# The last part of each sweep-1 stage: row residuals with two load buffers and one pass less, and four convolution heads moved between them

**Trace summary.** One profiled execution on the slowest core, in us unless ns is written; L12 is line 12 of the kernel. 1 busy time (PEld: TensorE's weight loads), 2 busy tenths in 40 slices (PEclk: granted clock), 3 DMA queues, 4 the chain that ended last, 5 costly groups with the idle time before them and its releaser, 6 DMA issues.

```text
span 2672.5 us, 32533 instructions; the slowest of 8 cores (2650.2 to 2672.5 us)
## 1 busy us (share of the span) xinstructions
PE 1489.2 (56%) x10400; PEld 825.2 (31%) x10400; DVE 1545.3 (58%) x2224; ACT 551.3 (21%) x768; POOL 114.4 (4%) x137
## 2 busy tenths in 40 slices
PE   0186575673764856737739514545454564647474
PEld 0032232232322322323323202333333342516161
DVE  0465566655665666566555548483838373747465
ACT  0030130210300301203003012232323232414151
POOL 0001000010010010100100000000000000000000
PEclk9998686785895877868859756777777787868786
DMA  8510400302203103012021061303030303021110
GB/s 146 102 49 0 126 32 16 126 16 63 95 0 119 40 8 134 16 47 102 9 80 47 16 172 34 105 22 110 18 106 21 103 25 103 25 85 43 68 52 32
DMA packets 75229, 168.07 MB, mean 63 GB/s; under 512 B 38080, under 2 KB 38208, under 8 KB 69952
## 3 DMA queue, kind: packets, MB, share of 16 engines
q1 hardware_dynamic: 59632, 100.98, 12.3%
q0 software_dynamic: 15440, 65.02, 8.8%
HBM read 113.55 MB, written 67.11 MB: 68 GB/s over the span
## 4 chain that ended last, share of the span: by engine, by line
PE 37%; DVE 33%; DMA 13%; issue 11%; ACT 4%; DVEq 1%; SPq 1%; ACTq 0%; POOLq 0%
DVE s_cv L277 9%; DVE s_zb L956 8%; PE PS L426 8%; PE PS L505 4%; PE PS L533 4%; PE PS L832 3%; PE PS L562 3%; DMA s_xb<-x 3%; PE PS L881 2%; PE PS L836 2%; PE PS L884 2%; PE PS L989 2%; PE PS L594 2%; PE PS L992 2%; DMA s_wq<-wqkv 2%
## 5 line engine op out<-in xcount | busy, mean ns | idle before, releaser
L426 PE MATMUL PS<-s_xnfm,s_wq 128*128 128x512 bf16 x1536 | 366.7, 397 | 50.0 <-ACT s_qk L448 47.9
L277 DVE SCALAR_TENSOR_TENSOR s_cv<-s_vh,s_cw,s_cv 128x512 bf16<-128x512 bf16 x384 | 298.3, 777 | 41.4 <-DVE s_cv L277 1.4
L852 DVE RECIPROCAL s_rr<-PS 128x512 f32<-128x512 f32 x64 | 214.9, 3357 | 113.9 <-PE PS L836 113.7
L899 ACT ACTIVATE s_er<-PS,s_con 128x768 bf16<-128x768 f32 (+5 forms) x256 | 226.7, 889 | 150.7 <-PE PS L884 150.2
L881 PE MATMUL PS<-s_q,s_kr 128*128 128x128 bf16 x1288 | 185.6, 230 | 107.7 <-DMA s_q<-q_sp 101.2
L426 PEld LDWEIGHTS PS<-s_xnfm,s_wq 128*128 128x128 bf16 x1536 | 151.9, 101 | 261.8 <-issue 102.9
L956 DVE RECIPROCAL s_zb<-s_zb 128x1024 f32<-128x1024 f32 x32 | 209.6, 6551 | 36.8 <-ACT s_zb L951 36.8
L448 ACT CAST s_vh<-PS 128x512 bf16<-128x512 f32 x64 | 37.5, 587 | 819.4 <-PE PS L426 819.4
L884 PE MATMUL PS<-s_id,s_mlog 128*128 128x128 bf16 x1288 | 186.4, 230 | 0.0
L562 PE MATMUL PS<-s_xr,s_wv 128*128 128x512 bf16 x512 | 139.8, 439 | 61.4 <-DVE s_rg L571 44.4
L881 PEld LDWEIGHTS PS<-s_q,s_kr 128*128 128x128 bf16 x1288 | 132.6, 103 | 114.1 <-issue 112.0
(11 more groups left out here) (100 smaller groups left out, 1928.3 us busy)
## 6 DMA issues: line engine op xcount, KB each, us to landing
s_xa<-x SPq DMA_DIRECT2D x32, 512.0 KB, 4.4
s_xb<-x SPq DMA_DIRECT2D x32, 512.0 KB, 4.2
p_sp<-s_p POOLq DMA_DIRECT2D x32, 512.0 KB, 4.9
s_p<-p_sp SPq DMA_DIRECT2D x32, 512.0 KB, 7.4
y<-s_p SPq DMA_DIRECT2D x32, 512.0 KB, 3.6
q_sp<-s_qk POOLq DMA_DIRECT2D x8, 1024.0 KB, 4.2
k_sp<-s_qk POOLq DMA_DIRECT2D x8, 1024.0 KB, 4.2
vt_sp<-s_vt POOLq DMA_DIRECT2D x8, 1024.0 KB, 8.1
```

The lines of the kernel that those rows point to most:

```text
L277: cinc(e.scalar_tensor_tensor(s1_cv[:, ch, :], src, s_cw[:, ch, j:j + 1], s1_cv[:, ch, :], ALU.mult, ALU.add))
L426: last = e.matmul(bank(bsel, 0, 512), s1_wq[:, kc, 128 * m:128 * (m + 1)], s1_xnfm[:, kc, 1:513], start=(kc == 0), stop=(kc == 7), skip_gr ...
L852: cinc(e.reciprocal(s2_rr[:, 512 * half:512 * half + 512], PS[:, 512 * (6 + half): 512 * (6 + half) + 512]))
L899: return e.activation(s2_er[:, eslot, 0:128 * n], src, AF.Exp, bias=s_con[:, 0:1], scale=s_con[:, 1:2])
```

**Starting point.**

| | before |
|---|---|
| time, median of 2 runs | 2674.37 us (2673.12 to 2675.62) |
| profiled execution: time / span of its slowest core | 2674.25 us / 2672.5 us |
| spans of the eight cores | 2650.2 to 2672.5 us |
| TensorE matmul busy | 1489.2 us (56%) |
| VectorE busy | 1545.3 us (58%) |
| ScalarE busy | 551.3 us (21%) |
| mean granted TensorE clock, core 5 | 0.774 of full speed |

**Task.**

```python
xn = layernorm(x)                                  # over the 1024 channels, no scale or shift
# L0_attn_ref(xn) = xn + ripple(xn);  ripple: 8 heads of 128
q, k, v = split(xn @ Wqkv)
tele = softmax over 14 earlier positions (0, 1, 2, 4, ... 4096 back) of q.k, times v
conv = depthwise causal convolution of v, 7 taps per channel
fq, fk = elu(q) + 1, elu(k) + 1
low  = fq @ (sum fk v) / (fq . sum fk + 1e-6)
ripple = (tele + conv + low) @ Wo
# L0_ffn_ref(xn): xr, xk are mixes of xn and xn one row before
ffn = sigmoid(xr @ W_r.T) * (square(relu(xk @ W_k.T)) @ W_v.T)
y = x + xn + ripple + ffn                          # x is [8, 4096, 1024] float32
```

**Modification.**

- Heads 4 to 7 of the convolution leave their four places and stand in the row loop, one after each row tile. The spill of the convolution moves behind the loop.
- x is loaded into two buffers in turn. The second, `s1_xb2`, lies over the first four heads of `s1_qk`, whose spill the load waits for; the next stage's writes of q wait for the last row tile.
- The row tiles' transposes and loads wait for the tile two before, not for the one before.
- x + (x - mu)·rs becomes x·(1 + rs) - mu·rs: one pass and the PSUM add in place of three passes. The two factors are made beside the normalization, two one-column instructions per row tile.

```diff
+    qk_off = st1["off"]
     s1_qk = a1("s1_qk", [128, H, 512], BF16)
+    s1_xb2 = nc.alloc_sbuf_tensor_at("s1_xb2", [128, C], F32, offset=qk_off)
...
-                cinc(e.reciprocal(s1_st[:, 16 + 4 * pp + rt:17 + 4 * pp + rt], s1_st[:, 4 + rt:5 + rt]))
+                cinc(e.reciprocal(rs, s1_st[:, 4 + rt:5 + rt]))
                 cwt(e)
-                return e.tensor_scalar(s1_xnb[:, rt, :], s1_xnb[:, rt, :],
...
+                cinc(e.tensor_scalar(s1_xnb[:, rt, :], s1_xnb[:, rt, :], mu, rs,
+                                     ALU.subtract, ALU.mult))
+                cinc(e.tensor_tensor(mu, mu, rs, ALU.mult))
+                cwt(e)
+                return e.tensor_scalar(rs, rs, 1.0, None, ALU.add)
...
                 extra = [("d_q", 16 * st), ("d_k", 16 * st),
-                         ("dve", fk_scr_done[st - 1] if st > 0 else 0)]
+                         ("dve", fk_scr_done[st - 1] if st > 0 else 0),
+                         ("dve", pas_last[st - 1] if st > 0 else 0)]
...
-            if m == 3:
-                emit_conv_head(st, 4)
-            if m == 7:
-                emit_conv_head(st, 5)
...
-        emit_conv_head(st, 6)
...
-        emit_conv_head(st, 7)
-        W("gpsimd", (lambda st: lambda e: e.dma_start(out=cv_sp[st], in_=s1_cv[:]))(st),
...
+            xbuf = s1_xb if rt % 2 == 0 else s1_xb2
...
-            wts = [("dve", ffn_tt[7]), ("dve", pdone), ("pe", kv_pe[st])]
+            wts = [("dve", ffn_tt[7]), ("pe", kv_pe[st]),
+                   ("dve", pas_arr[rt - 2] if rt >= 2 else prev_pas)]
...
-                waits=[("dve", pdone), ("d_xb0", 16 * g)], inc="d_xb0", amt=16)
...
+            lwts = [("d_xb0" if rt % 2 == 0 else "d_xb1", 16 * (g // 2))]
+            lwts.append(("dve", pas_arr[rt - 2] if rt >= 2 else prev_pas))
+            if rt == 1:
+                lwts.append(("d_k", 16 * (st + 1)))
+                lwts.append(("dve", fk_scr_done[st]))
...
-                cinc(e.tensor_scalar(s1_p[:, rt % 2, :], s1_xb[:],
...
-                                     ALU.subtract, ALU.mult))
-                cwt(e)
-                cinc(e.tensor_tensor(s1_p[:, rt % 2, :], s1_p[:, rt % 2, :], s1_xb[:], ALU.add))
+                cinc(e.tensor_scalar(s1_p[:, rt % 2, :], xbuf[:],
+                                     s1_st[:, 16 + 4 * pp + rt:17 + 4 * pp + rt],
                                      s1_st[:, 8 + 4 * pp + rt:9 + 4 * pp + rt],
+                                     ALU.mult, ALU.subtract))
                 cwt(e)
                 return e.tensor_tensor(s1_p[:, rt % 2, :], s1_p[:, rt % 2, :],
                                        PSb[:, 1024 * (5 + slot): 1024 * (5 + slot) + 1024], ALU.add)
...
+            emit_conv_head(st, 4 + rt)
...
+        W("gpsimd", (lambda st: lambda e: e.dma_start(out=cv_sp[st], in_=s1_cv[:]))(st),
+          waits=[("dve", convh_done[st][7]), ("d_cv", 16 * st)], inc="d_cv", amt=16)
```

More of the change, by code:

```diff
@@ L333, in ln2_fn @@
             def ln2_fn(e, sl=sl, rt=rt, pp=pp):
-                cinc(e.reciprocal(s1_st[:, 16 + 4 * pp + rt:17 + 4 * pp + rt], s1_st[:, 4 + rt:5 + rt]))
+                mu = s1_st[:, 8 + 4 * pp + rt:9 + 4 * pp + rt]
+                rs = s1_st[:, 16 + 4 * pp + rt:17 + 4 * pp + rt]
+                cinc(e.reciprocal(rs, s1_st[:, 4 + rt:5 + rt]))
                 cwt(e)
-                return e.tensor_scalar(s1_xnb[:, rt, :], s1_xnb[:, rt, :],
-                                       s1_st[:, 8 + 4 * pp + rt:9 + 4 * pp + rt],
-                                       s1_st[:, 16 + 4 * pp + rt:17 + 4 * pp + rt],
-                                       ALU.subtract, ALU.mult)
+                cinc(e.tensor_scalar(s1_xnb[:, rt, :], s1_xnb[:, rt, :], mu, rs,
[3 more added lines that the diff above has]
+                return e.tensor_scalar(rs, rs, 1.0, None, ALU.add)
             W("vector", ln2_fn, waits=[("act", stds[rt])], inc="dve")
@@ L651, in build_nc @@
         kv_pe[st] = pl.val["pe"]
-        emit_conv_head(st, 7)
-        W("gpsimd", (lambda st: lambda e: e.dma_start(out=cv_sp[st], in_=s1_cv[:]))(st),
-          waits=[("dve", convh_done[st][7]), ("d_cv", 16 * st)], inc="d_cv", amt=16)
-        xbl = 0
-        pdone = pas_last[st - 1] if st > 0 else 0
+        pas_arr = [0] * 4
         pp = st % 2
+        prev_pas = pas_last[st - 1] if st > 0 else 0
         for rt in range(4):
@@ L670, in fT_fn, with pas_fn @@
                 return last
-            wts = [("dve", ffn_tt[7]), ("dve", pdone), ("pe", kv_pe[st])]
+            wts = [("dve", ffn_tt[7]), ("pe", kv_pe[st]),
+                   ("dve", pas_arr[rt - 2] if rt >= 2 else prev_pas)]
             W("tensor", fT_fn, waits=wts, inc="pe")
             ftd = pl.val["pe"]
-            W("sync", (lambda rt, r=4 * st + rt: lambda e: e.dma_start(
-                out=s1_xb[:], in_=x_d[128 * r:128 * (r + 1), :]))(rt),
-                waits=[("dve", pdone), ("d_xb0", 16 * g)], inc="d_xb0", amt=16)
-            xbl = pl.val["d_xb0"]
-            def pas_fn(e, rt=rt, slot=slot, pp=pp):
-                cinc(e.tensor_scalar(s1_p[:, rt % 2, :], s1_xb[:],
+            lwts = [("d_xb0" if rt % 2 == 0 else "d_xb1", 16 * (g // 2))]
[3 more added lines that the diff above has]
+                lwts.append(("dve", fk_scr_done[st]))
+            W("sync", (lambda rt, xbuf=xbuf, r=4 * st + rt: lambda e: e.dma_start(
+                out=xbuf[:], in_=x_d[128 * r:128 * (r + 1), :]))(rt),
+                waits=lwts, inc=("d_xb0" if rt % 2 == 0 else "d_xb1"), amt=16)
+            xbl = (("d_xb0" if rt % 2 == 0 else "d_xb1"),
+                   pl.val["d_xb0" if rt % 2 == 0 else "d_xb1"])
+            def pas_fn(e, rt=rt, slot=slot, pp=pp, xbuf=xbuf):
+                cinc(e.tensor_scalar(s1_p[:, rt % 2, :], xbuf[:],
+                                     s1_st[:, 16 + 4 * pp + rt:17 + 4 * pp + rt],
                                      s1_st[:, 8 + 4 * pp + rt:9 + 4 * pp + rt],
-                                     s1_st[:, 16 + 4 * pp + rt:17 + 4 * pp + rt],
-                                     ALU.subtract, ALU.mult))
-                cwt(e)
-                cinc(e.tensor_tensor(s1_p[:, rt % 2, :], s1_p[:, rt % 2, :], s1_xb[:], ALU.add))
+                                     ALU.mult, ALU.subtract))
                 cwt(e)
@@ L690, in build_nc @@
             W("vector", pas_fn,
-              waits=[("pe", ftd), ("d_xb0", xbl),
+              waits=[("pe", ftd), xbl,
                      ("d_p", 16 * (g - 1) if g >= 1 else 0)], inc="dve")
-            pdone = pl.val["dve"]
+            pas_arr[rt] = pl.val["dve"]
             W("gpsimd", (lambda st, rt, g=g: lambda e: e.dma_start(
                 out=p_sp[st, :, rt, :], in_=s1_p[:, rt % 2, :]))(st, rt),
-                waits=[("dve", pdone), ("d_p", 16 * g)], inc="d_p", amt=16)
-        pas_last[st] = pdone
+                waits=[("dve", pas_arr[rt]), ("d_p", 16 * g)], inc="d_p", amt=16)
+            emit_conv_head(st, 4 + rt)
+        pas_last[st] = pas_arr[3]
         p_spilled[st] = pl.val["d_p"]
+        W("gpsimd", (lambda st: lambda e: e.dma_start(out=cv_sp[st], in_=s1_cv[:]))(st),
+          waits=[("dve", convh_done[st][7]), ("d_cv", 16 * st)], inc="d_cv", amt=16)
     sweep1_p = p_spilled[NST - 1]
```

**After the run.** Faster: a run takes 5.1% less time than it did.

The changed kernel is faster: the ratio to the kernel before is 0.9485 (95% interval 0.9463 to 0.9507). The profiled execution took 2533.89 us, with a span of 2532.1 us on its slowest core (core 4). Both kernels have disturbed, slower executions; ratios leave them out.

The account below looks back on a forecast made before the run. Taking VectorE's line as the bound in each sweep-1 stage, it gained 10.9 us there plus 1 to 2 us from TensorE's earlier start: about 12 us over eight stages, some 97 us, sweep 2 unchanged; 2575 us, range 2545 to 2610.

Parts of the forecast that it names:

- the two old places around the fk·v sums: Sweep 1, before the fk·v sums and before the row loop: convolution heads gone, about 4.8 us gained at each per stage.
- the row loop would come out 4.9 us longer a stage: Row loop, VectorE: three reloads hidden, 13.3 us, and four adds saved, 5.2 us, against four heads put in, 23.4 us.
- the factors would cost 1.4 us: VectorE, each sweep-1 stage: the small factor instructions added for the folded pass take about 1.4 us.
- the old places of the heads: Four places in each sweep-1 stage where heads delayed TensorE: removal gives 2.8 + 3 × 4.8 = 17.2 us.
- the V product: V product in sweep 1: removing its convolution head gives 2.8 us a stage, from 44.4 us of waits over 16.
- the v transposes: Transposes of v in sweep 1: removing the convolution head ahead of them gives 4.8 us a stage.
- The strongest way to the other side: Projection stalls leave R and K at TensorE's low clock: 19 us a stage lost, 2730 us; thought unlikely, slower given 0.02.
- TensorE's earlier start: Projection, sweep 1: starts some 26 us earlier, mostly lost to v and k evictions waiting; 1 to 2 us a stage allowed.

**Why the direction was right and the size too small.**

The main cause is that four of eight convolution heads, 5.8 us of VectorE each, stood ahead of work that TensorE was waiting for, and now run where VectorE had been waiting for x. With the heads alone moved, the one x buffer and the three passes kept, the kernel's ratio to the one before was 0.955, and a stage fell from 180.26 to 166.30 us; with the whole change the ratio is 0.9485 and the stage takes 163.09 us. The other 3.2 us are mainly the saved pass, four adds of 1.22 us a stage: the row loop falls from 37.12 to 31.64 us, and the factor instructions take 1.7 us of it back. The rest of the change without the moved heads gave 0.9781.

**The terms that held.** The forecast said that the two old places around the fk·v sums would give about 4.8 us each, that the row loop would come out 4.9 us longer a stage (three hidden reloads and four saved adds against four heads put in), and that the factors would cost 1.4 us. Measured were 4.63 us ahead of the fk·v sums and 4.88 us ahead of the row loop, 3.69 us in the loop and 1.62 us in the k loop.

**The term that was mis-sized: the old places of the heads, 17.2 us forecast, 21.8 us measured.** Over eight stages the missing 4.6 us are 37 us, about what the forecast fell short by (137.8 against 99 us); the smaller misses nearly cancel, the row loop 1.2 us a stage better and the cycle into the eighth stage 8 us better on one side, the other parts of the stage, the head of the run and sweep 2 on the other. It was wrong in the V product (2.8 us forecast, 5.48 measured) and in the v transposes (4.8 forecast, 6.85 measured), for two reasons.

First, the 2.8 us were 44.4 us of waiting divided by 16 waits, two a stage. The two are not alike, as one stage of the kernel before shows (start us, us, instructions, idle before):

```profile
957.54 8.75 PE L562 MATMUL PS<-s_xr,s_wv 128*128 128x512 bf16 x32 [2.11 <-DVE s_rg L571]
970.43 5.30 PE L562 MATMUL PS<-s_xr,s_wv 128*128 128x512 bf16 x16 [4.13 <-DVE s_rg L571]
```

The first stands behind the last head of the K product, which stayed; it is 0.4 to 2.5 us long, 13.5 us over the eight stages before and 10.5 us after. The second stands behind the head of the V product, which went; it is 3.8 to 4.1 us long, 30.9 us over the eight stages. So 3.9 us a stage went, not the mean of 2.8. Likewise the idle time before the v transposes fell from 70.3 to 23.9 us, 5.8 us a stage, where 4.8 had been carried over from another place.

Second, the forecast counted a removed wait by its length alone, and the wait also lowered TensorE's clock for the work behind it. Lines of the kernel before, 200 to 1590 us, V product and v transposes (matmuls, busy us, mean ns, idle us before them):

```profile
L562 PE MATMUL PS<-s_xr,s_wv 128*128 128x512 bf16 x512 | 139.8, 439 | 61.4 <-DVE s_rg L571 44.4 <-POOL s_xr L545 17.0
...
L594 PE MATMUL PS<-s_id,s_vh 128*128 128x128 bf16 x256 | 29.2, 285 | 70.3 <-DVE s_vt L608 70.3
```

and of the kernel after, 200 to 1460 us:

```profile
L568 PE MATMUL PS<-s_xr,s_wv 128*128 128x512 bf16 x512 | 126.5, 410 | 27.5 <-POOL s_xr L551 17.0 <-DVE s_rg L577 10.5
...
L596 PE MATMUL PS<-s_id,s_vh 128*128 128x128 bf16 x256 | 20.8, 227 | 23.9 <-DVE s_vt L610 23.9
```

The same matmuls take 13.3 and 8.4 us less, 2.7 us a stage together. The granted clock shows it in windows of 5 us (length, busy us and instructions of PE, PEld, DVE, ACT, POOL, then the granted clock, DMA share, GB/s). Before, the end of the V product and the transposes:

```profile
970.00:975.00 5.00, 4.57 (x14) 1.77 (x15) 1.57 (x3) 0.00 (x0) 0.00 (x0) 0.66 0.01 3
975.00:980.00 5.00, 1.17 (x12) 0.64 (x10) 3.75 (x6) 0.00 (x0) 0.00 (x0) 0.83 0.00 0
980.00:985.00 5.00, 1.02 (x9) 0.81 (x10) 3.27 (x6) 0.00 (x0) 0.00 (x0) 0.50 0.00 0
```

After, the same work:

```profile
895.00:900.00 5.00, 5.00 (x25) 2.24 (x24) 2.06 (x3) 0.00 (x0) 0.00 (x0) 1.00 0.01 3
900.00:905.00 5.00, 2.56 (x29) 1.65 (x26) 2.27 (x4) 0.00 (x0) 0.00 (x0) 1.00 0.00 0
```

The clock is 0.50 (1.2 GHz) behind the idle time of 6.86 us before, and 1.00 (2.4 GHz) in the same transposes after, where the V product ran through and the waits are about 1 us. With extra matmuls in the two idle times and every wait left in place, the old kernel gained 2.65 us a stage in these two parts and its ratio was 0.9929: that is the clock's share of the 4.6 us, and the other 2 us are the waits read too short (3.9 + 5.8 us against 2.8 + 4.8).

The Trainium skill, page "TensorE: Matmul & The Clock Gate", section "What's actually happening", lists two states of the clock, 1.2 and 2.4 GHz, and says that no value between them was measured. The traces agree: their records of the granted clock hold only 0.50 and 1.00, and the values between in the windows above are means of windows in which the clock changed. The same page of the Trainium skill, section "Loop structure matters more than you think", says that VectorE's copies out of PSUM do not cost TensorE its clock when the next matmuls follow at once. In this kernel they did not follow at once: the eviction stood behind a head, and the two groups after the 4.13 us of waiting took 5.30 us, where they take 3.61 us at the higher clock.

**The strongest way to the other side did not happen.** The forecast allowed that waits inside the projection would leave R and K at the low clock, for 2730 us. The waits came: 99.5 us before the projection's matmuls, against 42.2 us. What they cost shows in the projection itself (the kernel before, then the kernel after; matmuls, busy us, mean ns, idle us before them):

```profile
L426 PE MATMUL PS<-s_xnfm,s_wq 128*128 128x512 bf16 x1344 | 321.8, 398 | 42.2 <-ACT s_qk L448 41.3
...
L431 PE MATMUL PS<-s_xnfm,s_wq 128*128 128x512 bf16 x1344 | 354.8, 428 | 99.5 <-ACT s_qk L454 76.4 <-ACT s_vh L454 23.0
```

Its matmuls took 33.0 us longer over seven projections, 4.7 us each, at a granted clock of 0.83 in one from 950 to 960 us, for example. But the projection starts 31.7 us earlier, and VectorE's work, not TensorE's, sets the end of that part of the stage (below). The R and K products, with the transposes before them, were not touched: 42.63 us from the end of the work on k to the last eviction of K, 42.49 us before; the R product begins at 0.43 us a matmul and recovers to 0.219 us.

**TensorE's earlier start was mostly given back, as forecast.** The last row transposes no longer wait for the third row tile, and the projection starts 49.9 us after the last K eviction, where it had been 81.6 us: 31.7 us earlier, where some 26 us had been forecast. But ScalarE's evictions of v wait for the heads, 37.2 us in all from 200 to 1460 us, and those of k for VectorE's normalization and mixes. Only 0.70 us a stage was left, where 1 to 2 us had been allowed. The cycle into the eighth stage, from the seventh stage's last K eviction to the eighth's, shows that VectorE's normalization is what takes it: no rows are normalized ahead there, the part from the row loop's end to the first work on k fell from 28.09 to 21.25 us, and the cycle gained 25.4 us, 8 us more than the stages before it. That was not in the sum.

**The second x buffer did nothing that can be measured.** With one buffer in the changed kernel the stage took 163.09 us, as with two (ratio 0.9459, 0.9399 to 0.9519, against 0.9485): the reload, 4.2 us from issue to landing, starts when a row tile ends and is over before the 5.8 us head is.

**What to carry to other kernels.**

Where an engine waits for a transfer at one place, and at another its own long work holds up the engine that it feeds, move the long work into the wait: it hides the transfer and frees the other engine at once, and a second buffer may then be needless. The Trainium skill, page "Perfetto Trace Analysis", section "Optimization Strategy", says that where the most-contended engine changes over time, interleaving those stretches may help. The runs here agree in this one case: VectorE's heads, moved alone from where TensorE waited for them to where VectorE waited for x, took 13.96 us off a 180.26 us stage. When pricing a removed wait, look at each wait by its place rather than at the mean of a row that mixes two, and compare the durations of TensorE's work behind it at either clock.

**What the runs showed of the hardware that was not expected.**

Feeding TensorE work that nobody needs made the kernel faster: 36 extra matmuls a stage, in the old kernel's idle times, gave a ratio of 0.9929 (0.9896 to 0.9961), and the granted clock of the v transposes behind them was 1.00 where it had been 0.50. A transfer that had hardly shown came up as soon as another was hidden: the row loop of the old kernel waited once for the spill of the row tiles, 4.7 us from 200 to 1590 us; with the heads in their old places and the reload ahead it waited 13 times, up to 8.9 us and 75.3 us in all, from 200 to 1500 us of the slowest core.
